# A graph kernel on one core: the last block's weights turned by TensorE, two groups per block of x, a norm split over three engines

## The chip, the cores and the metric

The kernel runs on one core of a Trainium2 chip. The metric is the device time of one execution in microseconds; lower is better. Three runs of the kernel before gave 1567.46, 1568.14 and 1568.40 us (median 1568.14).

## What is computed

x has 3125 nodes of 256 features; 50000 edges (src, dst, weight), sorted by dst. Cut to what matters:

```python
h0 = segment_sum(weight[:, None] * x[dst], src, 3125) @ W0.T + b
x1 = layernorm(x + h0)
deg = maximum(segment_sum(1, dst), 1)
out = x1
for layer in range(5):
    agg = segment_sum(out[src], dst) / deg[:, None]
    out = relu((0.1 * x1 + 0.9 * agg) @ W1)
result = layernorm(x1 + out)
```

The segment sums run over the nodes. The kernel turns them into products with two dense matrices: the weighted adjacency (wadj) for the first step, and the adjacency of edge counts (adj) for the five layers.

## The kernel before, in words

**Tiling.** The nodes are padded to 25 blocks (NB) of 128; the last block has 53 real rows, of which 64 (HALF) are multiplied. Values are kept as sums of two fp16 numbers, a high and a low part (x_hi and x_lo, both in `xs`), so that fp16 matmuls give enough precision.

**Edge stage (to about 729 us).** For windows of 16 nodes TensorE multiplies one-hot rows into PSUM, and ScalarE and VectorE copy the columns to `adj` and `wadj`. When a block d of 8 windows is done, SP turns `wadj` with DMA transposes, in 8 pieces (PIECES: blocks of the result 0 to 3, 4 to 6, 7 to 9 and so on, by 3) into four slots `wadjT`, and TensorE multiplies piece after piece with `y` = x W0.T (`multiply_piece`, L965: three matmuls of 256 columns a block of the result). VectorE adds each pair of blocks from PSUM to `h` (`add_piece`, L751). The pieces of block 24 come last, after those of block 23. `y`, `wadj` and other things lie in memory that the layers use again.

**Norm.** VectorE then normalizes `h` in 5 groups of 5 blocks (`layernorm`: statistics L785 and L788, the variance to ScalarE for a square root, L583, then five small steps L794 to L799, then five scalings L801 in place). ScalarE copies each normalized block to fp16 (x_hi, L589), VectorE subtracts (x_lo, `x1_lo`, L808). SP stores x1 (L358). x0 = 0.1 x1, transposed, is made by TensorE (two f32 transposes a block, L1048), copied by ScalarE into a ring of five places (L596, after all groups of x_hi) and stored by SP, 25 stores (L354).

**Layers.** adj's columns are cut into 7 groups (NG) of 448 (GW). For each of 5 layers and each group, TensorE runs through all 25 blocks of x, four matmuls a block (two halves of the features by high and low part, 128x448, L1038), into one of two pairs of PSUM banks. VectorE multiplies with `inv`, adds x0T (L859, L861), splits it into high and low parts with ScalarE (L611, L867), and in the next group's run, at b == 8 (b == 14 for the second group), TensorE multiplies the result with W1 (`make_blocks`, L1012, six matmuls a block). These blocks become the next layer's x_hi (ScalarE, L615) and x_lo (VectorE, L873). The order on TensorE is written out by hand in that loop.

**Degrees.** In layer 0, VectorE sums the rows of each group of adj (`sum_blocks`, L814 and L816, 11 steps), TensorE multiplies the sum by ones (`sum_degrees`, L1000, three matmuls, at fixed b), and VectorE makes `inv` of it (`mean_factors`, L826 and L827).

**SP's queue** is in order: DMA transposes, the reload of a spilled part of adj (L347), W1 (L350), x1 stores, x0 stores, a wait for all of these, and then for each layer and group the load of x0T (after `mean_lo` of the group before, L369) and of `inv`.

## Time and profile before

| what | us |
|---|---|
| median of three runs | 1568.14 |
| lowest, highest | 1567.46, 1568.40 |
| profiled execution, its own time | 1569.72 |
| its span in the trace | 1568.0 |
| TensorE busy | 1419.0 |
| VectorE busy | 964.4 |
| ScalarE busy | 590.9 |
| GpSimd busy | 170.0 |

Engines are named PE (TensorE), PEld (its weight loads), DVE (VectorE), ACT (ScalarE), POOL (GpSimd) and SP (SyncE, which issues the DMAs). Times count from the start of the span. L965 is line 965 of the kernel. Clock is the share of full speed that TensorE was granted: 1.00 is 2.4 GHz, 0.50 is 1.2 GHz. Times of the profile are those of one execution.

### The profile page before, as it was taken

To read this page: it belongs to the slowest core of one execution; us is meant where nothing else is said; L and a number is where in the kernel's file an instruction comes from. 1 tells how busy PE (TensorE), PEld (TensorE's weight loads), DVE (VectorE), ACT (ScalarE), POOL (GpSimd) and SP (SyncE) were. 2 spreads that over 40 slices of the span, in tenths; PEclk is the share of its full clock that TensorE was granted. 3 is DMA by queue.
4 is the path that set the end of the run, shared out by engine and by line. 5 is a ranking of instruction groups with operands and counts; after the bars stand their busy time and mean duration, and the time that the engine had idled before them with its cause. 6 is when DMAs were issued, how large, how long until landed. Compare 5 with 4: busy or idle time off the path is not lost.

```text
span 1568.0 us, 31862 instructions
## 1 busy us (share of the span) xinstructions
PE 1419.0 (91%) x8398; PEld 798.7 (51%) x8399; DVE 964.4 (62%) x2947; ACT 590.9 (38%) x1667; POOL 170.0 (11%) x703
## 2 busy tenths in 40 slices
PE   3777899999999989898479999999999999999996
PEld 2422455555555555455244555555555555555553
DVE  6566799999999999998847765222222212223444
ACT  1567777777767667674231110111110101110000
POOL 2422222222221111110000000000000000000000
PEclk9999999999999999999589999999999999999998
DMA  3000233323334344445340000111110011131013
GB/s 107 1 0 16 76 64 59 60 59 65 70 69 78 70 75 80 76 85 92 121 126 25 25 25 18 36 36 36 36 36 26 29 36 36 36 117 38 18 36 100
DMA packets 195483, 85.88 MB, mean 55 GB/s; under 512 B 168175, under 2 KB 194019, under 8 KB 194950
## 3 DMA queue, kind: packets, MB, share of 16 engines
q1 hardware_dynamic: 195334, 84.25, 22.7%
q8 instruction: 50, 0.82, 0.2%
q14 instruction: 99, 0.81, 0.2%
HBM read 31.85 MB, written 11.40 MB: 28 GB/s over the span
## 4 chain that ended last, share of the span: by engine, by line
PE 70%; DVE 11%; issue 8%; ACT 6%; DMA 2%; ACTq 1%; DVEq 1%; POOLq 0%; POOL 0%; SPq 0%
PE ps L1038 42%; PE ps L945 6%; PE ps L1012 5%; PE ps L948 5%; PE ps L942 5%; PE ps L965 5%; DVE h L751 3%; ACT lo_rows L531 2%; ACT wadj L544 2%; ACT adj L547 1%; DVE lo_rows L736 1%; DMA wadjT<-wadj 1%; DVE key_rows L738 1%; PE ps L477 1%; DVE lo_rows L742 1%
## 5 line engine op out<-in xcount | busy, mean ns | idle before, releaser
L1038 PE MATMUL ps<-adj,xs 128*128 128x448 f16 x3500 | 679.0, 354 | 12.7 <-DVE xs L808 12.7
L1038 PEld LDWEIGHTS ps<-adj,xs 128*128 128x128 f16 x3500 | 344.0, 98 | 325.9 <-issue 17.9
L965 PE MATMUL ps<-y,wadjT 128*128 (+2 forms) x1875 | 245.3, 279 | 13.6 <-DMA wadjT<-wadj 3.9
L942 PE MATMUL ps<-key_rows,lo_rows 128*128 128x400 f16 x658 | 221.1, 336 | 29.0 <-DVE key_rows L738 19.2
L531 ACT ACTIVATE lo_rows<-lo_rows,scal 128x128 f16<-128x128 f16 x658 | 231.4, 398 | 29.9 <-DVE lo_rows L736 29.6
L945 PE MATMUL ps<-key_rows,lo_rows 128*128 128x400 f16 x658 | 222.0, 337 | 22.8 <-ACT lo_rows L531 12.4
L859 DVE TENSOR_TENSOR mean<-ps,inv 128x448 f32<-128x448 f32 x70 | 43.7, 625 | 310.9 <-PE ps L1038 306.7
L611 ACT ACTIVATE hT<-x0T 128x448 f16<-128x448 f32 x70 | 40.4, 577 | 488.6 <-DVE x0T L861 488.6
L948 PE MATMUL ps<-key_rows,lo_rows 128*128 128x400 f16 x658 | 220.4, 335 | 1.1 <-DVE lo_rows L742 0.2
L965 PEld LDWEIGHTS ps<-y,wadjT 128*128 128x128 f16 (+1 forms) x1875 | 178.2, 100 | 83.2 <-issue 25.3
L751 DVE TENSOR_TENSOR h<-ps,h 128x512 f32<-128x512 f32 (+1 forms) x325 | 204.5, 659 | 12.1 <-PE ps L965 12.1
L738 DVE TENSOR_SCALAR key_rows<-iota_key,scal 128x400 f16<-128x400 f16 x658 | 208.2, 316 | 0.2 <-issue 0.2
L442 POOL TENSOR_TENSOR scal<-tab,win_key 128x4 f32 (+1 forms) x658 | 146.1, 225 | 513.7 <-ACT lo_rows L531 329.6
L736 DVE TENSOR_SCALAR lo_rows<-iota_lo,scal 128x128 f16<-128x128 f16 x658 | 162.9, 248 | 55.6 <-PE ps L948 26.9
L544 ACT ACTIVATE wadj<-ps 128x400 f16<-128x400 f32 x196 | 98.8, 504 | 161.4 <-PE ps L948 150.9
L534 ACT ACTIVATE lo_rows<-lo_rows,scal 128x128 f16<-128x128 f16 x329 | 129.4, 393 | 0.0
L724 DVE TENSOR_TENSOR wadj<-ps,wadj 128x400 f16<-128x400 f32 x196 | 111.3, 568 | 12.4 <-ACT wadj L544 11.2
L942 PEld LDWEIGHTS ps<-key_rows,lo_rows 128*128 128x128 f16 x658 | 64.2, 98 | 106.7 <-issue 50.4
L945 PEld LDWEIGHTS ps<-key_rows,lo_rows 128*128 128x128 f16 x658 | 64.2, 98 | 101.3 <-ACT lo_rows L531 71.5
L873 DVE SCALAR_TENSOR_TENSOR xs<-ps,xs 128x256 f16<-128x256 f32 x100 | 42.5, 425 | 110.4 <-ACT xs L615 110.4
L547 ACT ACTIVATE adj<-ps 128x400 f32 (+1 forms) x196 | 97.5, 498 | 0.0
L1012 PE MATMUL ps<-w1s,hT 128*128 128x256 f16 x750 | 89.1, 275 | 3.9 <-DVE hT L867 3.8
(119 smaller groups left out, 691.4 us busy)
## 6 DMA issues: line engine op xcount, KB each, us to landing
x0T<-x0T_scratch SPq DMA_DIRECT2D x35, 448.0 KB, 3.8
inv<-inv_scratch SPq DMA_DIRECT2D x28, 224.0 KB, 3.8
wadjT<-wadj SPq DMA_TRANSPOSE x200, 2.7
x_scratch<-h SPq DMA_DIRECT2D x5, 640.0 KB, 2.9
x0T_scratch<-x0T_ring SPq DMA_DIRECT2D x25, 128.0 KB, 2.1
h<-x_scratch SPq DMA_DIRECT2D x1, 3200.0 KB, 11.4
h<-in_x SPq DMA_DIRECT2D x1, 3072.0 KB
adj_scratch<-adj SPq DMA_DIRECT2D x1, 1600.0 KB, 5.7
```

The source lines that it names most:

```text
L442: nc.gpsimd.tensor_tensor(out=scal[:, s, q, :], in0=tab[:, chunk + q, :], in1=win_key[:, w, :], op=ALU.subtract).then_inc(scal_ready[s][q], 1)
L531: nc.scalar.activation(rows[:, q, 1, :], rows[:, q, 0, :], ACT.Copy, scale=scal[:, s, q, 2:3]).then_inc(wh_made[s][q], 1)
L544: nc.scalar.activation(wadj[slot][:, :, 0, bass.ds(column, WIN)], ps[:, WGT + side, 0:NB * WIN].rearrange("p (b j) -> p b j", j=WIN), ACT. ...
L736: nc.vector.tensor_scalar(rows[:, q, 0, :], iota_lo[:], scal[:, s, q, 1:2], None, ALU.is_equal).then_inc(lo_made[s][q], 1)
L738: nc.vector.tensor_scalar(key_rows[s][:, q], iota_key[:], scal[:, s, q, 0:1], None, ALU.is_equal).then_inc(key_made[s][q], 1)
L751: nc.vector.tensor_tensor(out=h[:, 2 * q:2 * q + n, :], in0=ps[:, L0B + q % 4, 0:n * D].rearrange("p (b c) -> p b c", c=D), in1=h[:, 2 * q ...
L942: nc.tensor.matmul(ps[:, CNT + side, 0:NB * WIN], lo_rows[s][:, q, 0, :], keys, start=first, stop=True, skip_group_check=True)
L945: nc.tensor.matmul(ps[:, WGT + side, 0:NB * WIN], lo_rows[s][:, q, 1, :], keys, start=first, stop=True, skip_group_check=True)
L948: nc.tensor.matmul(ps[:, WGT + side, 0:NB * WIN], lo_rows[s][:, q, 2, :], keys, start=False, stop=True, skip_group_check=True).then_inc(ro ...
L965: last = nc.tensor.matmul(to, wadjT[p % SLOTS][0:rows, b - PIECES[p][0], a, :], y[0:rows, d * 2 + c, :], start=(n == 0), stop=(n == 2))
L1012: last = nc.tensor.matmul(ps[:, ZL + b % NZL, 0:D], hT[:, k, a, at_:at_ + P], w1s[:, k, c, :], start=(n == 0), stop=(n == 3 * KC - 1))
L1038: last = nc.tensor.matmul(ps[:, AGG + n % 2 * 2 + k, 0:GW], xs[:, layer % 2, b, c, k * P:(k + 1) * P], adj[:, g * GH:(g + 1) * GH, b, :], ...
```

## The change

- **Turning.** SP's loop over d stops before the last block. TensorE transposes `wadj` of block 24 itself, 50 matmuls with an fp16 identity (`turn_piece`), in 8 pieces into the PSUM banks 0 to 3: pieces 0 to 3 behind pieces 3 to 6 of block 23, pieces 4 to 7 behind pieces 0 to 3 of block 24. ScalarE copies each piece to its slot of `wadjT`. GpSimd makes the identity (`identh_late`).
- **Norm.** `layernorm` is split into `statistics` and `scales`. VectorE does the statistics of groups 0 and 1, and the scales of group 0, between the additions of block 24 (behind p == 4 and p == 6). It scales no block: it makes rstd and shift = -mean * rstd, and ScalarE applies them twice a block, once to x_hi in fp16, once to `h` in place. GpSimd subtracts for x_lo.
- **x0.** ScalarE copies x0 blocks between its groups: 0 to 4 behind group 2, 5 to 14 behind group 3, 15 to 24 behind group 4. SP stores them in that order behind x1's groups. The load of x0T waits for the x0 blocks that it reads.
- **First layer.** For groups 0 and 1 TensorE takes each block of x once: eight matmuls, two on each weight tile, for b up to 21; the last three blocks are done for group 0, then for group 1. x0 is turned from b == 8 to b == 21, 25 blocks in 14 steps. The degree sums stand at b == 14 and 20, later ones at b == 23. The products of groups 0 and 1 stand in group 2's run, at b == 8 and b == 17. `inv` has two buffers, and VectorE makes both groups' sums in advance.

The diff, cut to its core:

```diff
-            for d in range(NB):
-                sp.wait_ge(wgt_copied, count(wgt_copied, min((d + 1) * WPB, NWU)))
+            for d in range(NB - 1):
+                sp.wait_ge(wgt_copied, count(wgt_copied, (d + 1) * WPB))
...
             for n in range(NB // G):
-                sp.wait_ge(x1_ready, n + 1)
+                sp.wait_ge(x_hi, (n + 1) * G)
                 sp.dma_start(x1_dram[:, n * G:(n + 1) * G, :], h[:, n * G:(n + 1) * G, :]).then_inc(x1_stored, 16)
-            for b in range(NB):
-                store_x0T(b)
-
-            for j in range(XR):
-                sp.wait_ge(x0_stored[j], 16 * (NB // XR))
-            sp.wait_ge(x1_stored, 16 * (NB // G))
+                for b in x0_copies(n):
+                    store_x0T(b)
...
+            pool.wait_ge(l0_done, count(l0_done, (NB - 3) * NB))
+            nc.gpsimd.tensor_copy(identh_late[:], identf[:]).then_inc(ident_made, 1)
+            for b in range(NB):
+                pool.wait_ge(x_hi, b + 1)
+                nc.gpsimd.tensor_tensor(out=xs[:, 0, b, 1, :], in0=h[:, b, :], in1=xs[:, 0, b, 0, :],
+                                        op=ALU.subtract).then_inc(x_lo, 1)
...
+            def scale_blocks(n):
+                act.wait_ge(x1_scaled, n + 1)
+                for b in range(n * G, (n + 1) * G):
+                    nc.scalar.activation(xs[:, 0, b, 0, :], h[:, b, :], ACT.Identity, bias=shift[:, b:b + 1],
+                                         scale=rstd[:, b:b + 1])
+                    nc.scalar.activation(h[:, b, :], h[:, b, :], ACT.Identity, bias=shift[:, b:b + 1],
+                                         scale=rstd[:, b:b + 1]).then_inc(x_hi, 1)
...
+            for p, blocks in enumerate(PIECES):
+                act.wait_ge(wadj_turned, p + 1)
...
+                nc.scalar.activation(wadjT[p % SLOTS][0:HALF, 0:len(blocks)], turn_places[p % 4][:, 0:len(blocks)],
+                                     ACT.Copy).then_inc(wadjT_copied, 1)
...
+            EARLY = 2
+            for n in range(EARLY):
+                deviation(n + 1, G)
+            act.wait_ge(l0_done, count(l0_done, NB * NB))
             for n in range(NB // G):
-                deviation(n + 1, G)
...
+                scale_blocks(n)
+                if n + EARLY < NB // G:
+                    deviation(n + EARLY + 1, G)
+                copy_x0(x0_copies(n))
...
+            def scale_group(n):
+                blocks = norm_group(n)
+                scales(blocks, n + 1)
+                part = slice(blocks[0], blocks[-1] + 1)
+                nc.vector.scalar_tensor_tensor(out=shift[:, part], in0=mean_var[:, part, 0], scalar=-1.0, in1=rstd[:, part],
+                                               op0=ALU.mult, op1=ALU.mult).then_inc(x1_scaled, 1)
+            for p in range(WPB):
+                add_piece(NB - 1, p)
+                if p in (4, 6):
+                    n = p // 2 - 2
+                    dve.wait_ge(l0_added, count(l0_added, (NB - 1) * NPAIR + PAIRS[p][-1] + 1))
+                    statistics(norm_group(n), n + 1)
+                    if n > 0:
+                        scale_group(n - 1)
...
+            for n in range(normed_groups, NB // G):
+                scale_group(n - 1)
+                statistics(norm_group(n), n + 1)
...
+            for g in range(2):
+                sum_blocks(g)
+                mean_factors(g)
...
             for p in range(n - 2, WPB):
                 multiply_piece(NB - 2, p)
+                if 0 <= p - (WPB - 1 - AHEAD) < AHEAD:
+                    turn_piece(p - (WPB - 1 - AHEAD))
             for p in range(WPB):
                 multiply_piece(NB - 1, p, HALF)
+                if p + AHEAD < WPB:
+                    turn_piece(p + AHEAD)
...
+            def turn_x0(b):
+                pe.wait_ge(x_hi, b + 1)
+                if b >= 2:
+                    pe.wait_ge(x0_copied, b - 1)
...
+            LAG, APART = 8, 3
+            turned_x0 = 0
+            for b in range(NB - APART):
+                pe.wait_ge(x_lo, b + 1)
+                aggregate(0, b, (0, 1))
...
+                while b >= LAG and turned_x0 * (NB - APART - LAG) < (b - LAG + 1) * NB:
+                    turn_x0(turned_x0)
+                    turned_x0 += 1
+                if b == 14:
+                    sum_degrees(0)
+                if b == 20:
+                    sum_degrees(1)
...
             for layer in range(LAYERS):
-                for g in range(NG):
+                for g in range(2 if layer == 0 else 0, NG):
                     n = layer * NG + g
-                    if n >= 2:
-                        pe.wait_ge(meant, 2 * (n - 1))
+                    pe.wait_ge(meant, 2 * (n - 1))
                     for b in range(NB):
...
+                        if layer == 0 and b == NB - 2:
+                            sum_degrees(g)
+                        if b == 8:
+                            pe.wait_ge(mean_lo, 2 * n if n > 2 else 2)
...
+                            make_blocks(*divmod(n - 1 if n > 2 else 0, NG))
+                        if n == 2 and b == 17:
+                            pe.wait_ge(mean_lo, 4)
+                            make_blocks(0, 1)
```

## Rows read from the trace of the kernel before

**Rows 1.** The page's head, and the engines of its chain of waits.

```profile
span 1568.0 us, 31862 instructions
...
PE 70%; DVE 11%; issue 8%; ACT 6%; DMA 2%; ACTq 1%; DVEq 1%; POOLq 0%; POOL 0%; SPq 0%
```

**Rows 2.** Windows by stage: from:to, length, busy of PE, PEld, DVE, ACT, POOL; clock; DMA.

```profile
740.50:756.70 16.20, 16.18 (x75) 10.57 (x75) 8.23 (x12) 0.00 (x0) 0.00 (x0) 0.50 0.70 187
756.70:769.30 12.60, 0.00 (x0) 0.00 (x0) 11.22 (x48) 4.37 (x11) 0.00 (x0) 0.50 0.15 60
...
774.50:791.80 17.30, 0.00 (x0) 0.00 (x0) 16.27 (x64) 5.60 (x19) 0.00 (x0) 0.58 0.25 104
791.80:797.90 6.10, 6.04 (x20) 3.44 (x21) 5.86 (x13) 1.44 (x5) 0.00 (x0) 0.50 0.39 118
...
834.60:838.20 3.60, 0.08 (x2) 0.05 (x2) 3.33 (x6) 0.00 (x0) 0.00 (x0) 1.00 0.00 0
...
866.30:1068.00 201.70, 201.70 (x1157) 113.01 (x1156) 92.35 (x147) 24.60 (x54) 0.00 (x0) 1.00 0.10 31
```

**Rows 3.** The chain of waits in order of time: start, length, what.

```profile
732.95 4.09 DMA wadjT<-wadj
...
737.26 3.20 DMA wadjT<-wadj
...
750.91 7.09 DMA w_raw<-in_L_gnn_W
...
798.92 0.22 PE ps L1048 x2
799.14 0.76 PE ps L1038 x4
...
862.12 0.57 PE ps L1000 x3
```

**Rows 4.** Timeline of TensorE: start, length, line, operation, count, idle before and its releaser.

```profile
827.96 2.14 PE L1012 MATMUL ps<-w1s,hT 128*128 128x256 f16 x18
...
838.74 11.68 PE L1038 MATMUL ps<-adj,xs 128*128 128x448 f16 x52
850.26 2.78 PE L1012 MATMUL ps<-w1s,hT 128*128 128x256 f16 x24
...
862.52 10.00 PE L1038 MATMUL ps<-adj,xs 128*128 128x448 f16 x52
```

**Rows 5.** Timeline of VectorE.

```profile
752.24 0.69 DVE L751 TENSOR_TENSOR h<-ps,h 128x512 f32<-128x512 f32 x1 [0.59 <-PE ps L965]
...
757.38 1.67 DVE L785 BATCH_NORM_STATS2 stat<-h 128x6 f32<-128x256 f32 x5
...
760.21 0.19 DVE L794 RECIPROCAL ln<-ln 128x5 f32<-128x5 f32 x1 [0.46 <-ACT ln L583]
...
761.23 1.71 DVE L801 TENSOR_SCALAR h<-h,mean_var,rstd 128x256 f32<-128x256 f32 x5
...
793.79 6.56 DVE L816 TENSOR_TENSOR halves_sum<-halves_sum,adj 128x896 f16<-128x896 f16 x10
...
820.98 2.95 DVE L827 RECIPROCAL inv<-inv 128x448 f32<-128x448 f32 x1
823.96 0.62 DVE L859 TENSOR_TENSOR mean<-ps,inv 128x448 f32<-128x448 f32 x1
```

**Rows 6.** Timeline of ScalarE.

```profile
758.02 0.63 ACT L579 ACTIVATE w1s<-w_raw 128x512 f16<-128x512 f32 x1 [29.46 <-DMA w_raw<-in_L_gnn_W]
...
762.97 1.64 ACT L589 ACTIVATE xs<-h 128x256 f16<-128x256 f32 x5 [2.79 <-DVE h L801]
```

**Rows 7.** Groups of GpSimd's instructions.

```profile
L425 POOL TENSOR_TENSOR h<-h,bias 128x256 f32<-128x256 f32 x25 | 18.1, 727 | 39.1 <-PE ps L466 37.9
```

**Rows 8.** DMA issues: SP's timeline, and the page's row (KB each, us to landing).

```profile
820.09 0.58 SPq L369 DMA_DIRECT2D x0T<-x0T_scratch  x1
...
x0T<-x0T_scratch SPq DMA_DIRECT2D x35, 448.0 KB, 3.8
```

More of the change, by code:

```diff
@@ L206, in gnn_resnorm_kernel, with x0_copies @@
     NPAIR = (NB + 1) // 2
+    turn_places = [ps[0:HALF, bank, :].bitcast(F16).rearrange("p (b h c) -> p b h c", h=2, c=P) for bank in range(4)]
+    def x0_copies(n):
+        return range(max(n - 2, 0) * G, (n - 1) * G if n < NB // G - 1 else NB) if n >= 2 else range(0)
     PAIRS = [[q for q in range(NPAIR) if min(2 * q + 1, NB - 1) in blocks] for blocks in PIECES]
@@ L341, in _ @@
                     ).then_inc(wadjT_ready[p % SLOTS], 16)
-                if d < NB - 1:
-                    for i in range(SLOTS):
-                        sp.wait_ge(wadjT_ready[i], 32 * (d + 1))
-                    sp.sem_inc(wadj_free, 1)
+                for i in range(SLOTS):
+                    sp.wait_ge(wadjT_ready[i], 32 * (d + 1))
+                sp.sem_inc(wadj_free, 1)
             sp.wait_ge(adj_spilled, 16)
@@ L368, in _ @@
                         sp.wait_ge(mean_lo, 2 * (layer * NG + g))
+                    else:
+                        sp.wait_ge(w1_split, 1)
+                    if layer == 0:
+                        for b in range(min((g + 1) * GW // P + 1, NB)):
+                            if b >= g * GW // P:
+                                sp.wait_ge(x0_stored[b % XR], 16 * (b // XR + 1))
                     sp.dma_start(x0T[:], x0T_dram[:, :, g * GW:(g + 1) * GW]).then_inc(x0T_loaded, 16)
@@ L585, in _ @@
[L585 to L597 removed]
+                nc.scalar.activation(ln[:, n % 2, 1, 0:blocks], ln[:, n % 2, 0, 0:blocks], ACT.Sqrt).then_inc(std_ready, 1)
@@ new lines, in scale_blocks, with copy_x0 @@
+            def scale_blocks(n):
[5 more added lines that the diff above has]
+                                         scale=rstd[:, b:b + 1]).then_inc(x_hi, 1)
+            def copy_x0(blocks):
+                for b in blocks:
+                    act.wait_ge(x0_turned, b + 1)
+                    if b >= XR:
+                        act.wait_ge(x0_stored[b % XR], 16 * (b // XR))
+                    nc.scalar.activation(x0T_ring[:, b % XR], ps[:, X0B[b % 2], 0:D].rearrange("p (k c) -> p k c", k=KC),
+                                         ACT.Copy, scale=ALPHA).then_inc(x0_copied, 1)
@@ L777, in _, with statistics @@
                 add_piece(NB - 2, p)
-            for p in range(WPB):
-                add_piece(NB - 1, p)
-            def layernorm(blocks, n):
+            def statistics(blocks, n):
                 w = len(blocks)
@@ L803, in layernorm @@
                 return last
-            def x1_lo(n):
-                for b in range(n * G, (n + 1) * G):
-                    dve.wait_ge(x_hi, b + 1)
-                    nc.vector.tensor_tensor(out=xs[:, 0, b, 1, :], in0=h[:, b, :], in1=xs[:, 0, b, 0, :],
-                                            op=ALU.subtract).then_inc(x_lo, 1)
             def sum_blocks(g):
@@ L858, in _ @@
                             dve.wait_ge(meant, 2 * n + k)
-                        link(nc.vector.tensor_tensor(out=mean[:], in0=ps[:, AGG + n % 2 * 2 + k, 0:GW], in1=inv[:],
+                        link(nc.vector.tensor_tensor(out=mean[:], in0=ps[:, AGG + n % 2 * 2 + k, 0:GW], in1=inv[n % 2][:],
                                                      op=ALU.mult))
@@ L1015, in make_blocks, with aggregate @@
                     last.then_inc(out_done, 1)
+            def aggregate(layer, b, groups):
+                for k in range(KC):
+                    for c in range(2):
+                        for g in groups:
+                            n = layer * NG + g
+                            last = nc.tensor.matmul(ps[:, AGG + n % 2 * 2 + k, 0:GW], xs[:, layer % 2, b, c, k * P:(k + 1) * P],
+                                                    adj[:, g * GH:(g + 1) * GH, b, :],
+                                                    start=(b == 0 and c == 0), stop=(b == NB - 1 and c == 1),
+                                                    skip_group_check=True)
+                    if b == NB - 1:
+                        last.then_inc(agg_done, 1)
```

142 lines of the change are left out of this document (71 added, 71 removed).

## The prediction, made before the changed kernel was run

> **What bounds the kernel now.** I read the page's head and its chain first [rows 1]: the span is 1568.0 us, and 70% of the chain is TensorE, so time goes only where TensorE stands still, runs at the slow clock, or has less to do. Then the windows by stage [rows 2]. From 866.3 us on, TensorE is busy without a gap at full clock, and the change leaves that work as it is. What the change touches lies between the end of the edge windows (729 us) and 866.3 us, where group 2 of the first layer ends: the last row of TensorE's timeline [rows 4] starts at 862.52 with that group's last 20 matmuls, 3.8 us at 0.19 each (10.00 us for 52). In that stretch three things are to be seen. The last block of the edge matrix waits for its DMA transposes (landed at 740.5) [rows 3], and its 75 matmuls take 16.18 us, 0.216 us each, at a granted clock of 0.50 [rows 2]. TensorE then stands for 12.6 us while VectorE normalizes alone, does three blocks of x, and stands again for 17.3 us, because ScalarE copies its first x0 blocks only after all five groups. The rest of group 0 begins at 791.8 and at the slow clock. Last, it waits 3.6 us for the second sum of halves, after which the clock is down for a while: 52 matmuls took 11.68 us where the same row later shows 10.00.
>
> The profiled execution took 1569.72 us by its own clock, 1.6 above the median of the runs (1568.14). Sums are made against 1569.72 and shifted by 1.6 at the end.
>
> **Until the first x_lo.** The transposes of the last whole block still land at 737.0 [rows 3], and its matmuls end at 738.2 as before. Of the turns on TensorE, four pieces go in front of that (26 instructions, beside the wait for the DMA) and four after it (24). No row shows an fp16 turn of this kind; from below it costs nothing (in the wait), from above the 0.11 us of an f32 one [rows 3], and I take 0.08, so 0.5 us for each of the four. ScalarE's eight copies out of PSUM were not there before: at most 1 us each (512 columns of w1 took 0.63, five copies of 256 columns 1.64 [rows 6]), beside TensorE's 1 us of a piece, ScalarE idle otherwise. VectorE now carries the path. Its add takes 0.64 us of a pair with PE-bound gaps of 0.59 now [rows 5]. If the clock stays at full rate, the eighth pair is added at 738.2 + 16 blocks at 0.33 + 4 turns at 0.5 + 0.65 = 746.1. Then statistics of group 0, 2.35 us (757.38 to 759.73, before the 0.46 of waiting) [rows 5], three adds (1.95), statistics of group 1 (2.35), and five small steps and one more of 0.2 us (760.21 to 761.23 are five) [rows 5] = 1.2: the first group's scales stand at 754.0. GpSimd's copy of the identity falls into idle time long before. The adj and w1 loads follow the DMA transposes on SP's queue; the w1 load landed 7.1 us after its issue [rows 3], so at 745 now, before it is wanted. ScalarE's scaling with two per-partition operands isn't in the trace: below, the plain copy's 0.33 us; above, the 0.63 of a copy twice as long; two more operands to fetch can't double it, and I take 0.40, near the copy of the same length [rows 6]. GpSimd's subtraction is bounded by its f32 bias addition of the same size, 0.73 us [rows 7], from below 0.5, from above 1.5; I take 0.75. First x_lo: 754.0 + 0.8 + 0.75 + 0.1 = 755.7.
>
> The doubt is the clock. The 64-row matmuls stood at 0.50 for 16.2 us though TensorE was busy throughout [rows 2]; they had started slow. Now they start fast, after continuous work. If they stay fast, the above holds; if the clock falls in their middle, x_lo comes 1 us later; if they are slow from the start, about 5 us. I take 0.5 us more: **756.2**, where the trace has 769.3. The Trainium skill (TensorE: Matmul & The Clock Gate, Part 1, What's actually happening) says that sustained activity releases the throttle; by that rule the old stretch should have become fast, and this trace disagrees with it for 64 rows.
>
> **From there to the end of group 2.** TensorE's work at full clock is the same as before: 300 matmuls at 0.189 = 56.8; 25 pairs of x0 turns at 0.22 = 5.4 [rows 3]; three degree sums at 0.57 = 1.7 [rows 3]; the products of the first two groups, 18 (to 24 as 2.78 us [rows 4]) and 24, at 0.11 = 4.6. Sum 68.5. Sharing a block between two groups does not shorten this, since each matmul still streams 448 columns; it makes each block of x worth 1.5 us instead of 0.76, so that the supply (ScalarE 0.8, GpSimd 0.75 a block) keeps ahead. On top:
> - Slow start: TensorE has stood some 5 us; before, it ran 6.1 us at 0.50 after the 17.3 us gap [rows 2]. Of about 5.3 us half is lost: 2.6.
> - ScalarE's order. It scales group 3 only after x0 copies 0 to 4, and group 4 only after 5 to 14. While it scales (10 at 0.40 = 4.0 us), TensorE's x0 turns find both banks taken. In block 11 the eighth turn waits for a copy that comes after the scaling: 4.5 us from there, less the 1.5 us of a block's matmuls, 3.2 lost. In block 17 the same with one more block of cover: 1.4.
> - VectorE sums the halves of both groups in advance (ten steps in 6.56 and one more, 7.2 us each) [rows 5]. Between the degree sum at block 14 and that at block 20 lie 3.6 us of reciprocal and 7.2, against some 12 us of TensorE: nothing.
> - Group 2 reuses group 0's banks, so it waits for both of group 0's means. Those wait for the load of x0T, which SP issues behind all 25 x0 stores. (SP's five x1 stores now wait for ScalarE instead of VectorE and stand between the x0 stores; each is due before the x0 copies behind it exist, so they hold up nothing.) The last copy falls beside the last turn; issue 0.6, landing 3.8 [rows 8], then 2.7 for two multiplies and adds (0.62 each) [rows 5], against 4.5 us of TensorE: 2.9 lost.
> - The sum of halves for group 2 stands on VectorE behind group 1's four blocks, made at block 17. From there 2.6 + 0.8 + 7.2 = 10.6 us until the degree sum at block 23, which TensorE reaches after 2.6 + 4.5: 3.5 lost. This is the old 3.6 us stall, moved.
> - After the old stall the clock fell, for 1.7 us of loss [rows 4]. Three stalls are now of about that length. I take one and a half falls: 2.8. From below none, from above three, 5.5.
> Sum: 756.2 + 68.5 + 2.6 + 4.6 + 2.9 + 3.5 + 2.8 = 841.1, against 866.3: **25.2 us less**.
>
> Afterwards: from degree sum to the products it takes 3.66 (reciprocal with its scaling) + 4.0 (823.96 to 827.96) = 7.66 us [rows 4, 5], and TensorE has 10 blocks, 7.57, since the degree sum moved to block 23; 0.1 us in each of four groups, 0.4. The second inv buffer changes no wait in the later layers: its load still stands behind x0T's. Result: 1569.7 - 25.2 + 0.4 = 1544.9 for the profiled execution, **1543.3** for the median.
>
> **A shared port.** VectorE's sum of halves for group 1 (from about 791 us) meets the last GpSimd subtractions (789 to 793). The trace has no moment where the two engines read like this, so it bounds nothing; if each of up to four VectorE steps waited for one subtraction of 0.73, it would be 3 us, of which 2 are covered. The Trainium skill (SBUF — State Buffer, Who interferes with whom) says that VectorE with two SBUF inputs and GpSimd reading SBUF shut each other out for whole instructions. By that the sum would be 1 us higher, or more if the small scale steps suffer too.
>
> **Rivals.**
> A. The forecast, 1539 to 1548: chance 0.50.
> B. The order costs nothing: ScalarE's scaling is as short as its copy and turns never find the banks taken. Without the 4.6 and half of the falls: 1537. For it: bounds of 0.33; against: the order in the code. Chance 0.20.
> C. The clock: 64-row work slow from the start (+4.5) and a fall after each stall (+2.7): 1550. For it: the 16.2 us at 0.50; against: it had been idle before. Chance 0.15.
> D. VectorE and GpSimd wait for each other, in the sum of halves and in the small scale steps as well: 20 steps by half a subtraction (0.36) are 7 us on VectorE, of which all but 3 to 6 lie ahead of TensorE's need: 1546 to 1549. The Trainium skill's page on SBUF, cited above, is for it. Chance 0.09.
> E. Slower: GpSimd becomes the bound. All x_lo of the first layer now come from it, one by one. Up to 1.9 us a block (755.5 + 25 blocks + 4.5 against the end of group 1 at 808) nothing happens; each 0.1 beyond costs 2.5 us, and from 2.9 us on the change loses. At 3.0 it gives 1571. For it: this operand mix isn't in the trace; against: 0.73 of the bias addition. Chance 0.03.
> F. It doesn't do what it says: x1's groups aren't ready sooner since VectorE's additions still end the block, and ScalarE with twice the work eats the rest; within 0.2% of before (3 us). Chance 0.03.
>
> **Numbers.** The likeliest is 1543. The range, 1535 to 1551, takes in A, B and C and most of D. What a measurement of this kernel can tell from no change is about 0.2%, 3 us; faster has A to D, 0.94.
>
> **What would show it.** The 75 matmuls of 64 rows should end by 750 at clock 1.0, or 1 to 5 us later at 0.5. The first matmul on xs should start at 755 to 757, and the last of group 1 at 807. Waits on TensorE should be seen at block 11 (ScalarE x0 copy, 3 us), at the start of group 2 (VectorE's mean, behind the x0T load) and before the third degree sum (3.5 us). Group 2 should end near 841; from there both traces must have the same length. It is wrong if GpSimd's subtraction takes over 1.5 us, if ScalarE loads tables between its functions, or if the last 700 us differ by more than 1 us.

## The result, and the profile after

| kernel | median us | lowest to highest | ratio to before (95% interval) |
|---|---|---|---|
| before | 1568.17 | 1567.46 to 1568.40 | |
| changed | 1554.5 | 1550.12 to 1558.07 | 0.9913 (0.9897 to 0.9929) |

The change makes the kernel 13.7 us faster, where 24.8 were forecast: the median lies 3.5 us above the range that was given. The profiled execution of the changed kernel took 1556.30 us (span 1554.4), 1.8 above its median, and is 13.4 us shorter than that of before. The changed kernel's four runs lie 8 us apart, so a difference of 2 to 4 us between the medians of two variants is not clear by itself.

The page's head and its chain, to be set beside [rows 1]:

```profile
span 1554.4 us, 32013 instructions
...
PE 70%; DVE 11%; issue 8%; ACT 6%; ACTq 1%; DMA 1%; DVEq 1%; POOLq 0%; POOL 0%; SPq 0%
```

The shares say nothing of where the time went. The windows by stage do (columns as in [rows 2]):

```profile
738.20:749.90 11.70, 10.47 (x99) 8.03 (x99) 8.66 (x22) 5.27 (x8) 0.00 (x0) 1.00 0.31 124
749.90:756.40 6.50, 0.27 (x3) 0.00 (x1) 6.09 (x25) 2.16 (x5) 0.67 (x1) 0.66 0.00 0
756.40:762.40 6.00, 5.97 (x17) 2.44 (x18) 5.42 (x25) 5.82 (x14) 3.89 (x6) 0.52 0.27 109
779.00:782.90 3.90, 0.11 (x2) 0.04 (x1) 0.00 (x0) 3.90 (x10) 2.65 (x5) 0.97 0.07 20
782.90:786.40 3.50, 3.50 (x12) 1.83 (x13) 0.00 (x0) 0.49 (x2) 0.32 (x1) 0.55 0.86 297
790.20:794.00 3.80, 0.07 (x1) 0.00 (x0) 0.00 (x0) 3.80 (x10) 2.55 (x5) 0.85 0.06 16
794.00:799.70 5.70, 5.64 (x18) 3.12 (x19) 3.79 (x3) 0.95 (x3) 0.39 (x1) 0.50 0.53 184
816.10:819.40 3.30, 0.03 (x1) 0.00 (x0) 2.51 (x5) 0.58 (x1) 0.00 (x0) 1.00 0.00 1
819.40:827.20 7.80, 7.76 (x33) 3.67 (x34) 1.15 (x2) 0.58 (x1) 0.00 (x0) 0.78 0.21 59
843.30:846.80 3.50, 0.00 (x0) 0.00 (x0) 3.29 (x6) 0.00 (x0) 0.00 (x0) 1.00 0.00 0
846.80:856.70 9.90, 9.88 (x44) 4.76 (x45) 7.24 (x8) 1.15 (x2) 0.00 (x0) 0.83 0.03 3
856.70:1554.40 697.70, 682.33 (x3889) 381.05 (x3887) 235.77 (x479) 74.09 (x164) 0.00 (x0) 0.99 0.13 40
```

These rows show three things: the 75 matmuls of 64 rows, with 24 turns between them, now run at clock 1.00 in 11.7 us where they took 16.2 at 0.50 [rows 2]; then one long wait, and a slow start of the layers; and after that four waits of 3.3 to 3.9 us, each of them followed by a stretch in which the clock is at 0.50 for all or part of the time (0.55, 0.50, 0.78 and 0.83 on average over the rows). The last row begins with the products of group 2. The same 3889 matmuls lay in 872.40 to 1568.00 before:

```profile
872.40:1568.00 695.60, 680.65 (x3889) 380.95 (x3887) 235.78 (x479) 74.08 (x164) 0.00 (x0) 0.99 0.13 40
```

So 15.7 us are won up to that point, and 2.1 are given back behind it. TensorE's timeline names who ended the waits:

```profile
738.22 1.47 PE L1035 MATMUL ps<-y,wadjT 64*128 64x256 f16 x12 [0.88 <-DVE h L795]
...
756.43 16.60 PE L1110 MATMUL ps<-adj,xs 128*128 128x448 f16 x72 [6.26 <-POOL xs L483]
...
782.89 0.66 PE L1122 MATMUL ps<-identf,h 128*128 128x128 f32 x2 [3.79 <-ACT x0T_ring L618]
...
794.05 0.66 PE L1122 MATMUL ps<-identf,h 128*128 128x128 f32 x2 [3.79 <-ACT x0T_ring L618]
...
819.44 7.91 PE L1110 MATMUL ps<-adj,xs 128*128 128x448 f16 x32 [3.31 <-DVE x0T L928]
...
846.82 0.55 PE L1088 MATMUL ps<-halves_sum,ones_layers 128*128 128x448 f16 x2 [3.53 <-DVE halves_sum L858]
```

ScalarE's timeline at the first of them (L618 copies x0, L608 and L610 scale), and SP's row for the first x0T load:

```profile
777.18 0.38 ACT L618 ACTIVATE x0T_ring<-ps 128x256 f32<-128x256 f32 x1 [1.29 <-PE ps L1122]
777.46 0.59 ACT L608 ACTIVATE xs<-h,shift,rstd 128x256 f16<-128x256 f32 x1
...
781.88 0.59 ACT L610 ACTIVATE h<-h,shift,rstd 128x256 f32<-128x256 f32 x1
782.38 0.64 ACT L618 ACTIVATE x0T_ring<-ps 128x256 f32<-128x256 f32 x2
```

```profile
812.73 0.58 SPq L385 DMA_DIRECT2D x0T<-x0T_scratch  x1
```

Ten scalings fill 777.46 to 782.38, 0.49 us each, and TensorE's next x0 turn waits for the copy behind them. One statement ahead of the prediction is wrong, and the prediction worked with it: `x0_copies` gives 0 to 4, then **5 to 9**, then **10 to 24**, not 5 to 14 and 15 to 24. So the second wait comes at block 14 instead of 17.

### The profile page after: what moved, and what is told of

Its sections match the earlier page's. It is cut to its first block, busy times and chain, and to the rows that moved or that the text cites. A ratio compares the mean times of both kernels' runs of the same rounds, so it can differ in the third digit from the quotient of the medians.

```text
span 1554.4 us, 32013 instructions
## 1 busy us (share of the span) xinstructions
PE 1419.1 (91%) x8448; PEld 796.9 (51%) x8449; DVE 949.9 (61%) x2902; ACT 612.7 (39%) x1700; POOL 186.9 (12%) x729
## 4 chain that ended last, share of the span: by engine, by line
PE 70%; DVE 11%; issue 8%; ACT 6%; ACTq 1%; DMA 1%; DVEq 1%; POOLq 0%; POOL 0%; SPq 0%
PE ps L1110 40%; PE ps L1012 6%; PE ps L1100 5%; PE ps L1015 5%; PE ps L1009 5%; PE ps L1035 5%; DVE h L795 3%; ACT lo_rows L556 2%; ACT wadj L569 2%; DVE lo_rows L780 1%; ACT adj L572 1%; DVE key_rows L782 1%; PE ps L502 1%; DVE lo_rows L786 1%; DVE inv L869 1%
## 5 line engine op out<-in xcount | busy, mean ns | idle before, releaser
L1035 PE MATMUL ps<-y,wadjT 128*128 (+2 forms) x1875 | 238.7, 273 | 11.9 <-DVE h L795 4.7
L1035 PEld LDWEIGHTS ps<-y,wadjT 128*128 128x128 f16 (+1 forms) x1875 | 174.1, 98 | 77.7 <-issue 27.1
```

The lines of the kernel that those rows point to most:

```text
L1035: last = nc.tensor.matmul(to, wadjT[p % SLOTS][0:rows, b - PIECES[p][0], a, :], y[0:rows, d * 2 + c, :], start=(n == 0), stop=(n == 2))
```

## The experiments

The changed kernel is the base except where another is named. Each is compared with runs of the kernel before on the same chip (medians 1568.2 to 1569.3). The edge stage ahead does not end at the same moment in each execution: block 24's matmuls begin at 738.22 in the changed kernel's trace, at 740.36 in e6's and at 737.26 in e13's. Where two traces are compared below, "from block 24 on" counts from there.

| run | what | median us | ratio (95% interval) |
|---|---|---|---|
| e1 | x0 copies last | 1546.3 | 0.9861 (0.9846 to 0.9876) |
| e2 | four stalls filled | 1547.6 | 0.9870 (0.9855 to 0.9885) |
| e3 | x0T load early | 1550.7 | 0.9886 (0.9871 to 0.9901) |
| e4 | before, waits filled | 1566.8 | 0.9985 (0.9976 to 0.9994) |
| e5 | e1 and e3 | 1542.1 | 0.9835 (0.9815 to 0.9856) |
| e6 | e5, halves sooner | 1537.9 | 0.9807 (0.9786 to 0.9827) |
| e7 | turned by DMA | 1561.7 | 0.9956 (0.9943 to 0.9969) |
| e8 | no sharing | 1554.6 | 0.9920 (0.9898 to 0.9942) |
| e9 | e6, no sharing | 1545.0 | 0.9849 (0.9834 to 0.9864) |
| e10 | e6, start filled | 1537.1 | 0.9800 (0.9786 to 0.9813) |
| e11 | e6, group 0 sooner | 1535.2 | 0.9784 (0.9770 to 0.9799) |
| e12 | copies as read | 1552.2 | 0.9897 (0.9880 to 0.9913) |
| e13 | e9, degree sums moved | 1537.1 | 0.9796 (0.9783 to 0.9810) |
| e14 | e11, one root early | 1541.5 | 0.9819 (0.9806 to 0.9832) |

**e1: x0 copies behind all scaling.**

```diff
-        return range(max(n - 2, 0) * G, (n - 1) * G if n < NB // G - 1 else NB) if n >= 2 else range(0)
+        return range(NB) if n == NB // G - 1 else range(0)
-            LAG, APART = 8, 3
+            LAG, APART = 13, 3
```

> The changed kernel, with ScalarE's x0 copies all behind its fifth scaled group (instead of behind groups 2, 3 and 4), and TensorE's x0 turns from block 13 on instead of 8. Theory (the order on ScalarE costs two stalls of 3.79 us on TensorE, and each drops the clock for another 1.7 to 3.0 us, 12.3 us in all): both stalls gone, no clock fall before group 2, some 2 us of short waits in the denser turns, so 1544 us where the changed kernel has 1554.5. Rival (the stalls only move, since ScalarE must do the same work before TensorE's turns can end): within 2 us of 1554.5, with a wait of 6 us or more on the x0 copies at block 13. Second rival (the clock is lost anyway at other waits): 1548 to 1550, stalls gone but clock still at 0.50 for some 5 us there.

Measured 1546.3. TensorE's waits between 738 and 900 us, by who ended them (total, times, longest):

```profile
PE ps L1110 <- DVE x0T L928: 3.7, 1, 3.7
PE ps L1088 <- DVE halves_sum L858: 3.5, 1, 3.5
PE ps L1122 <- ACT x0T_ring L618: 2.6, 7, 0.5
```

Two waits of 3.79 have become seven of at most 0.5. The first theory holds. The medians differ by 8.2 us where it named 10.5, but it had taken its stalls from the profiled execution, which is 1.8 above the median; the profiled executions differ by 10.0 (1556.30 and 1546.27). That the stalls only move, since ScalarE must do the same work, is refuted: no wait for a copy is over 0.5 us. The edit also lets TensorE's turns begin later (LAG), and no run has one of the two without the other.

**e2: the stalls filled with work that nobody reads.**

```diff
+                    if turned_x0 in (7, 12):
+                        fill(18, 7)
...
+                    if n == 2:
+                        fill(15, 7)
                     pe.wait_ge(meant, 2 * (n - 1))
...
+                        if n == 2 and b == NB - 2:
+                            fill(16, 2)
```

> The changed kernel with matmuls that nobody reads, of 448 columns at 0.189 us, put on TensorE just ahead of its four stalls: 18 before the eighth and before the thirteenth x0 turn, 15 before group 2, 16 before the degree sum of group 2. They last 2.8 to 3.4 us, a little less than the stalls, so they take no time if the stalls stay as they are. Theory (idle of over 3 us drops the clock, 8.4 us lost after the four stalls in the profiled run): no clock fall after any of them, 1547 us, and a narrower spread of the runs. Rival (the slow matmuls after a stall come from something else than idle time): the clock falls all the same, 1554 to 1556. Rival (the fill delays what the stalls wait for): 1560 or more.

Measured 1547.6: 67 more matmuls, and 6.9 us less (8.9 between the profiled executions, 8.4 expected). Timeline of TensorE behind two of the fills:

```profile
782.55 0.41 PE L1122 MATMUL ps<-identf,h 128*128 128x128 f32 x2 [0.39 <-ACT x0T_ring L618]
782.79 1.68 PE L1110 MATMUL ps<-adj,xs 128*128 128x448 f16 x8
...
814.70 6.23 PE L1110 MATMUL ps<-adj,xs 128*128 128x448 f16 x32 [0.40 <-DVE x0T L928]
```

The turn ends its wait at the same distance from the layers' start as in the changed kernel (26.4 and 26.5 us), but the eight matmuls behind it take 1.68 us, where the changed kernel's took 3.03, and 32 take 6.23 instead of 7.91. So the slow matmuls do come from the standing still, and what a stall costs is itself and the clock behind it.

**e3: the first x0T load issued behind the 17th store.**

```diff
                 for b in x0_copies(n):
                     store_x0T(b)
+                    if b == 16:
+                        sp.wait_ge(w1_split, 1)
...
+                        sp.dma_start(x0T[:], x0T_dram[:, :, 0:GW]).then_inc(x0T_loaded, 16)
```

> The changed kernel with the first load of x0T issued on SP's queue behind the 17th x0 store instead of behind the 25th (it needs blocks 0 to 3 alone). Theory (group 2 waits 3.3 us for group 0's means, these for the load of 3.8 us behind all stores, and the clock falls after it for 1.9 us): the means follow the second inv at 813.5, TensorE waits under 1 us at group 2, 1549 to 1550 us. Rival (another wait ends there, VectorE's inv of group 1 and its two means): group 2 starts at 817 or later instead of 819.4, a gain of 1 to 2 us, 1553.

Measured 1550.7, a wait of 0.2 us at group 2 in place of 3.3. The theory holds in the trace; the gain is 3.8 us where 4.5 to 5.5 were named, and the intervals of e3 and of the changed kernel overlap slightly.

**e4: the kernel before, its waits for the transposes filled.**

```diff
+                if p == WPB - 1:
+                    pe.wait_ge(cnt_copied, count(cnt_copied, NWU))
+                    fill(6)
                 multiply_piece(NB - 2, p)
+            fill(10)
```

> The kernel before, with unread matmuls of 512 columns (0.216 us each at full clock) put into TensorE's two waits for the DMA transposes at the end: 6 before the last piece of block 23 and 10 before block 24. Nothing else is changed. Theory (a 64-row matmul keeps a fast clock fast and a slow clock slow): the 75 matmuls of 64 rows run at 1.00 and take 8.2 to 10 us instead of 16.2, VectorE's additions follow, and the kernel takes 1561 to 1562 us where it took 1568.2. Rival (64 rows pull the clock down by themselves within some us): half of that, 1564 to 1566. Rival (the clock was low for a cause other than the waits): 1568.

Measured 1566.8, in the second rival's neighbourhood by its time, but by its trace most of the slow stretch is gone and the gain was lost elsewhere. Three windows (columns as in [rows 2]), the last nine of the 75 matmuls and TensorE's first matmul on xs, and the chain of waits ahead of it:

```profile
740.50:744.00 3.50, 3.44 (x30) 2.74 (x30) 2.61 (x4) 0.00 (x0) 0.00 (x0) 1.00 0.70 136
744.00:748.00 4.00, 3.46 (x27) 2.31 (x27) 3.16 (x6) 0.00 (x0) 0.00 (x0) 1.00 0.77 149
748.00:752.00 4.00, 2.93 (x18) 1.76 (x18) 2.89 (x7) 0.00 (x0) 0.00 (x0) 0.72 0.94 261
```

```profile
749.39 1.77 PE L965 MATMUL ps<-y,wadjT 64*128 64x256 f16 x9 [0.19 <-DMA wadjT<-wadj]
766.91 1.65 PE L1046 MATMUL ps<-adj,xs 128*128 128x448 f16 x4 [15.75 <-DVE xs L808]
```

```profile
748.48 7.08 DMA w_raw<-in_L_gnn_W
```

The 75 matmuls start at 1.00 and end near 751 instead of 756.7. They do not keep that clock to their end: it fell at 749.8, in the last nine, which take 1.77 us where nine take 1.15 at full clock, though no wait among the 75 was over 0.25 us. So the first theory holds for 9.3 us, and the rival of the 64 rows, that they pull the clock down by themselves, is not refuted. The load of W1, behind the transposes on SP's queue, lands only at 755.6. ScalarE's copy of it stands ahead of its first square root, as does a table load of 1.28 us, so VectorE, ready at 754.2, stands still for 3.5 us until that root. Of 5.5 us, 2.4 arrive at the first x_lo. The changed kernel's earlier W1 load is therefore part of what it wins. A kernel before with that copy behind the root was not run.

**e5 and e6: the orders together.** e5 is e1 with e3. e6 puts VectorE's sum of halves for group 2 ahead of group 1's x_lo:

```diff
+                    if n == 1:
+                        dve.wait_ge(meant, 4)
+                        sum_blocks(2)
                     blocks = [b for b, _ in group_blocks(g)]
...
-                        if n == 2 and b == 17:
+                        if n == 2 and b == 21:
```

> The changed kernel with both orders altered: ScalarE's x0 copies behind all five scaled groups (run e1) and the first x0T load behind the 17th x0 store (run e3). Theory (the stalls are independent): 1546.3 less the 3.7 us of waiting at group 2 that e1 still showed and the 1.9 us of its clock fall, 1541 us; of the late stalls only that before group 2's degree sum is left. Rival (with the earlier x0 turns gone, the stores come so densely that the load waits in the queue all the same): 1545 to 1546.

> Run e5 with VectorE's sum of halves for group 2 put ahead of group 1's x_lo blocks, and TensorE's products of group 1 moved from block 17 to block 21 of group 2. Theory (the 3.5 us stall before group 2's degree sum comes from the order on VectorE, and the clock falls behind it): stall under 1 us, 4.5 us less than e5, 1536 to 1537. Rival (the stall moves to the products of group 1, which now wait for x_lo): a wait of 2 to 4 us there, 1539 to 1542.

Measured 1542.1 and 1537.9. In e6's timeline of TensorE two waits are left at and in group 2:

```profile
809.84 6.23 PE L1117 MATMUL ps<-adj,xs 128*128 128x448 f16 x32 [0.21 <-DVE x0T L932]
...
830.29 0.83 PE L1107 MATMUL ps<-w1s,hT 128*128 128x256 f16 x6 [0.45 <-DVE xs L947]
```

The three steps add up nearly as the theory has it (8.2, 4.2 and 4.2 us, each with its share of the clock). The rival's wait at the products is there, but is 0.45 us.

**e7: the last block turned by DMA transposes again.** SP's loop takes all d, and ScalarE's copies and TensorE's turns are gone:

```diff
-            for d in range(NB - 1):
+            for d in range(NB):
...
-                if p + AHEAD < WPB:
-                    turn_piece(p + AHEAD)
```

> The changed kernel with the last block's weights turned by SP's DMA transposes again, as before; all else as changed. Theory (turning on TensorE spares 2.3 us of waiting, keeps the clock fast through the 64-row matmuls, which saves 8, and lets the adj and w1 loads start early): the 75 matmuls end at 756 to 757 at clock 0.50, w1 lands at 758, the first x_lo comes at 762 to 764 instead of 756.4, so 1561 us. Rival (VectorE's additions and statistics bound that stretch, TensorE has slack): 1556 to 1558.

Measured 1561.7. The window of the 75 matmuls, and the chain's row for W1:

```profile
741.00:757.10 16.10, 16.10 (x75) 10.91 (x75) 10.36 (x25) 0.00 (x0) 0.00 (x0) 0.50 0.70 187
```

```profile
751.39 7.07 DMA w_raw<-in_L_gnn_W
```

The old 16.1 us at 0.50 are back, W1 lands at 758.5, and the layers start at 763.9 instead of 756.4. The turning is worth about 7 us of the change's 14. Three things go into it, and the run does not separate them: the matmuls start 2.8 us later, behind the transposes (741.0 against 738.2), they take 4.2 us longer, and W1 lands so late that VectorE, with its statistics done, waits 1.8 us more for ScalarE's first square root.

**e8, e9 and e13: without the sharing.** TensorE takes all blocks for group 0, then all for group 1.

```diff
-                aggregate(0, b, (0, 1))
+                aggregate(0, b, (0,))
...
+            for b in range(NB):
+                if b == 14:
+                    sum_degrees(1)
+                aggregate(0, b, (1,))
```

> The changed kernel without the sharing: TensorE takes all 25 blocks for group 0, x0 turns in it as before from block 8 on, then all 25 for group 1; degree sums at block 20 of the first pass and block 14 of the second. Theory (the new supply gives a block of x in 0.98 us, near TensorE's 0.76 for one group, and x0's turns start sooner in a pass of half the length, so the sharing buys nothing and makes the x0 copies, their stores and the x0T load late): TensorE stalls in the first pass for 10 to 13 us on x0 copies and x_lo, then runs the second pass without a wait; group 1 ends at 806 to 810 instead of 816, group 2 starts with no wait for x0T, 1540 to 1544 us. Rival (sharing is what hides the supply): the first pass starves, group 1 ends after 820, 1558 us or more.

> Run e6 (all three orders altered) without the sharing: TensorE takes the 25 blocks for group 0, then the 25 for group 1, with the x0 turns spread over the second pass. Theory (with the x0 copies out of ScalarE's way the sharing still buys nothing: 25 blocks are scaled in 25.2 us, so the first pass ends near 781.5 us whether or not it is shared, and the second pass with its turns takes 25): group 2 starts at 806 to 809 where e6 has 809.8, 1535 to 1538 us. Rival (the sharing is worth its keep once the stalls are gone): group 2 starts at 813 or later, 1541 us or more.

> Run e9 (one group a pass on top of e6's orders) with group 0's degree sum at block 2 of the second pass and group 1's at block 18. Theory (sharing buys nothing): no wait on the sum of halves; the first pass ends at 781 to 783 us, group 2 starts at 807 to 810 where e6 has 809.8, 1536 to 1539 us. Rival (sharing pays, since it keeps TensorE off the supply while the supply comes): group 2 starts at 813 or later, 1541 us or more.

e8 measured 1554.6, the same as with sharing, and against its expectation: group 2 needs no wait for x0T, but the x0 copies cost more, as TensorE reaches the turns before ScalarE is free. The row of its waits that stands first (total, times, longest):

```profile
PE ps L1122 <- ACT x0T_ring L618: 11.7, 3, 4.5
```

e9 measured 1545.0, which would have spoken for the sharing, but it had a wait of its own making (TensorE's timeline):

```profile
782.50 0.93 PE L1095 MATMUL ps<-halves_sum,ones_layers 128*128 128x448 f16 x2 [5.91 <-DVE halves_sum L861]
```

e13, the same with the degree sums moved out of the way, measured 1537.1. e6 has 1537.9; the intervals overlap. Group 2 starts at 807.23 where e6 has 809.84, but from block 24 on that is 70.0 us against 69.5. With the orders right, sharing a block between two groups is worth nothing that was measured.

**e10: e6 with 26 unread matmuls in the wait for the first x_lo.**

```diff
+            for _ in range(26):
+                nc.tensor.matmul(ps[:, 0, 0:GW], ones16_layers[:], adj[:, 0:GH, 0, :], start=True, stop=True)
```

> Run e6 with 26 unread matmuls of 448 columns (4.9 us at full clock) in TensorE's wait of 6.3 us for the first x_lo. Theory (that wait drops the clock, and the first 5 to 6 us of the layers run at 0.50, 3 us lost): clock 1.00 from the first block on, start still at 756.4, but the first blocks then wait for x_lo in part; 1535 us where e6 has 1537.9. Rival (the supply of x_lo, 0.98 us a block with gaps at the groups, is what the slow blocks were hiding): the clock stays up and the time is within 1 us of e6.

Measured 1537.1, 0.8 below e6, with overlapping intervals: unclear. The clock was 1.00 from the start on, but TensorE then came too early to its x0 turns at block 13, and the longest wait for a copy there grew from 0.3 to 2.0 us. That wait did not cost the clock. From its waits between 738 and 900 us:

```profile
PE ps L1129 <- ACT x0T_ring L621: 4.0, 7, 2.0
```

**e11 and e14: group 0's scales sooner.**

```diff
-                if p in (4, 6):
-                    n = p // 2 - 2
+                if p in (3, 6):
+                    n = p // 3 - 1
...
+                if p == 5:
+                    scale_group(0)
```

e14 has EARLY = 1 on top.

> Run e6 with VectorE's statistics of group 0 behind piece 3 of block 24 instead of piece 4, its scales behind piece 5, and the statistics of group 1 behind piece 6. Theory (the first x_lo waits for VectorE's statistics of group 1, which it doesn't need): TensorE starts the layers at 751.5 to 752.5 instead of 756.4, after a wait of 2 to 3 us, so the clock falls less often; 1531 to 1534 us. Rival (ScalarE may not write xs before TensorE's last product of block 24, and group 1's scales come no sooner): start at 753 to 754, a wait of 1 us at block 5, 1535 to 1536.

> Run e11 (group 0's statistics and scales sooner) with only the first square root ahead of ScalarE's first scaled group, the second behind it. Theory (in e11 ScalarE stood at the second square root, for group 1's statistics, until 754.6, though group 0's scales were there at 751.0): TensorE starts the layers at 752.5 to 753.5 after a wait under 2.5 us, the clock mostly stays up, 1530 to 1533 us. Rival (the scaled groups now come later one by one, each 1.3 us after its square root, and TensorE waits for x_lo at blocks 5 and 10): start as said, but waits of 2 us or more inside the pass, 1534 to 1537.

e11 measured 1535.2, but its layers started hardly sooner: at 756.72, from block 24 on 17.6 us against 18.2 in e6. VectorE's timeline has the last step of group 0's scales, ScalarE's the second root, and TensorE's the last 15 matmuls of block 24:

```profile
750.80 0.17 DVE L884 SCALAR_TENSOR_TENSOR shift<-mean_var,rstd 128x5 f32<-128x5 f32 x1
```

```profile
754.64 0.21 ACT L606 ACTIVATE ln<-ln 128x5 f32<-128x5 f32 x1 [6.08 <-DVE ln L834]
```

```profile
748.73 2.45 PE L1042 MATMUL ps<-y,wadjT 64*128 64x256 f16 x15 [0.65 <-DVE h L798]
```

ScalarE stands at the second root, for group 1's variance, while group 0 could be scaled. The median lies 2.7 us below e6's, and the intervals overlap. The traces show 1.7 of it: 0.6 at the start, and 1.1 in the first 112 matmuls (22.96 us against 24.05), as the clock came back sooner. It had fallen at 749.8, again among the 64-row matmuls: the 15 shown take 2.45 us, 1.83 in e14. e14 takes the root away and starts its layers at 754.27, after a wait of 2.5 us; from block 24 on that is 13.9 us, 3.7 sooner than e11. The clock fell in this wait all the same (0.57 from 756 to 760), and the 112 matmuls take 23.89 us where e10's take 21.36 at full clock. It is slower, 1541.5. TensorE's timeline, at the start and at its x0 turns:

```profile
754.27 23.89 PE L1117 MATMUL ps<-adj,xs 128*128 128x448 f16 x112 [2.49 <-POOL xs L486]
...
784.23 0.66 PE L1129 MATMUL ps<-identf,h 128*128 128x128 f32 x2 [5.63 <-ACT x0T_ring L621]
```

Each group's scaling now starts with ScalarE standing 1.5 us for its scales, so ScalarE ends later, and TensorE waits 5.6 us at the turns. The expectation's rival had this wait at x_lo; it is at the copies.

**e12: the copies split as the prediction had read them.**

```diff
+        return {2: range(0, 5), 3: range(5, 15), 4: range(15, NB)}.get(n, range(0))
```

> The changed kernel with the x0 copies split as the prediction had read them: 0 to 4 behind group 2, 5 to 14 behind group 3, 15 to 24 behind group 4 (the change has 5 to 9 and 10 to 24). Theory (the misread split accounts for part of the second stall, the mis-sized scaling of 4.9 us instead of 4.0 for the rest): first stall 3.8 us at block 11 as before; the second at block 17 instead of 14, 2.2 to 2.6 us long, with fewer clock falls; 1551 to 1553 us. Rival (the split does not matter, any stall of over 2 us costs the same through the clock): 1554 to 1555.

Measured 1552.2. The second wait is at block 17, where the prediction had it (TensorE's timeline):

```profile
799.36 0.41 PE L1122 MATMUL ps<-identf,h 128*128 128x128 f32 x2 [2.32 <-ACT x0T_ring L618]
```

It is 2.3 us long where 1.4 were forecast, and the eight matmuls behind it take 1.68 us: no clock fall after this one. The median is 2.3 us below the changed kernel's, with overlapping intervals; in the traces group 2 starts 77.3 us from block 24 on, against 81.2 in the changed kernel.

## Why the prediction was wrong

The mechanisms were those of the forecast, in its order: every wait that it named is in the trace, and of others only 0.9 us ahead of block 24, 1.2 inside it, and the old one of 3.8 us at the very end. The sizes were not. Up to the products of group 2 the prediction comes to 841.1 + 6.1 = 847.2 us, the trace has 856.8, 9.6 us more:

| term | forecast | measured | how measured |
|---|---|---|---|
| layers start | 756.2 | 756.4 | timeline |
| slow start | 2.6 | 3.0 | 72 matmuls in 16.60, less 13.6 |
| first wait for x0 copies | 3.2 | 3.8 | timeline |
| second wait for x0 copies | 1.4 | 3.8 | timeline |
| wait for x0T | 2.9 | 3.3 | timeline |
| wait for the sum of halves | 3.5 | 3.5 | timeline |
| clock behind the four waits | 2.8 | 8.4 | below |

- **Clock behind the waits: the step that failed.** "Three stalls are now of about that length. I take one and a half falls." There were four, and the clock was down behind each. From the chain of waits, here around the first two and the last (start, length, what):

```profile
782.89 0.66 PE ps L1122 x2
783.54 2.82 PE ps L1110 x8
...
794.72 1.12 PE ps L1088 x3
795.84 2.99 PE ps L1110 x8
...
846.82 0.74 PE ps L1088 x3
847.56 9.25 PE ps L1110 x40
```

  That is, 0.66 + 2.82 for what takes 0.22 + 1.51 behind the first (1.75 us); 0.66, 1.12, 2.99, 0.85 and 1.60 for 0.22, 0.57, 1.51, 0.44 and 1.51 behind the second (2.97); 7.91 for 6.05 (1.86); and 0.74 + 9.25 for 0.57 + 7.57 (1.85). Together 8.4. Some 0.2 of each is not the clock: behind a wait of 0.40 us and at full clock, e2's 32 matmuls take 6.23 us, not 6.05. e2 shows that it is the standing still that causes it: with the waits filled, these stretches run at full speed and the kernel takes 6.9 us less. The single row of before [rows 4] had the price nearly right, 1.7 in the text and 1.85 in its sum; four falls at 1.85 are 7.4. The error was to count falls as chances after having worked out waits as long as the one that had cost it. The other 1.0 is that a fall had no fixed price: of two waits of 3.79 us, the second cost more in the changed kernel (1.75 and 2.97), the first in e3 (1.9 behind the second, 3.1 behind the first, with the same code there).
- **Second wait for x0 copies.** The split of the copies was misread, so this wait was put at block 17 and given more cover. e12 has the split as read: 2.3 us there instead of 3.8 at block 14. The waits together came to 14.4 us, where 11.0 were forecast.
- **ScalarE's scaling** was put at 0.40 us and takes 0.49, the rows give 0.58 to 0.59 with the overlap. Ten of them are 4.9 us, not 4.0. That is e12's 0.9 us over the forecast at block 17; at block 11 it is 0.6, where the forecast's own "4.5 us from there, less the 1.5 us" makes 3.0 and not the 3.2 that it took. GpSimd's subtraction took 0.67, against 0.75.
- **The 64-row matmuls.** The forecast left open whether they keep a fast clock. In the changed kernel they do, 1.00 through 11.7 us, with 24 turns of 128 rows among them. Without turns they kept it for 9.3 us in e4, and it then fell under them; so it did in e11, behind a wait of 0.65 us. From a slow start they stayed at 0.50 through 16 us, before and in e7. So they did not bring the clock up, and whether they hold it is not shown beyond these stretches. The Trainium skill (TensorE: Matmul & The Clock Gate, Part 1, What's actually happening) has activity as what releases the throttle; here 16 us of it did not.
- **The first x_lo** was right to 0.2 us, with some luck. The eighth addition ended at 746.6 (746.1 forecast), the scales stood at 754.35 (754.0), and from there to the first matmul it took 2.1 us (1.65). The 0.5 us set aside for the clock was not needed, and covered most of this.
- **Behind group 2** 0.4 us of loss was forecast and 2.1 came (697.7 against 695.6 us for the same 3889 matmuls). From one group's products to the next it takes 21.7 us where it took 21.45, some 1 us over the four groups left. The last 24 products took 5.30 us where they took 4.31, the other 1.0. This one is no effect of the change: behind the same wait of 3.75 us, with the same code, they took 5.3 in e1, e4, e7, e9, e11, e12 and e14, and 4.1 to 4.3 in the other seven. The forecast called it a sign of being wrong if the last 700 us differed by more than 1 us, and it came. Its other two did not: GpSimd's subtraction took 0.67 us, and ScalarE's one table load, 1.28 us at 746.1, fell where ScalarE had nothing else to do.
- **Sharing.** The text held that it "makes each block of x worth 1.5 us instead of 0.76, so that the supply keeps ahead". That is true and was worth nothing: e8 and e13.
- **Rivals.** B (the order costs nothing, 1537) did not happen. That e6 comes to its number is chance: e6 also takes away the waits for x0T and for the sum of halves, which B kept. C was half right: the 64-row work was fast, the clock fell after every stall; its price for that, 2.7 us more, was counted for three stalls. D: VectorE's small steps are longer beside a subtraction of GpSimd, the same step 0.16 us alone and 0.56 beside one. VectorE's timeline of the changed kernel, and GpSimd's first subtraction:

```profile
753.58 0.16 DVE L841 TENSOR_TENSOR ln<-ln 128x5 f32<-128x5 f32 x1
...
755.74 0.56 DVE L841 TENSOR_TENSOR ln<-ln 128x5 f32<-128x5 f32 x1
```

```profile
755.62 0.67 POOL L483 TENSOR_TENSOR xs<-h,xs 128x256 f16<-128x256 f32 x1 [31.99 <-ACT h L610]
```

The step of 755.74 ends at 756.30, just as the subtraction ends at 756.29. The Trainium skill (SBUF — State Buffer, Who interferes with whom) states this exclusion, and the trace agrees with it. But only later groups' scales are hit, which TensorE does not wait for; the sums of halves (from 771.4 and from 799.4) run while GpSimd has nothing to subtract. E did not happen (0.67 us a block), nor did F.

**What the change's parts are worth.** The turning on TensorE about 7 us (e7). The rest, about 7, is what remains for the norm on three engines and the copies between its groups, net of the four waits and their clock; no run takes these apart. Sharing: nothing (e8, e13). Three changes of order alone are worth another 16.6 us (e6: 1537.9, ratio 0.9807). e11, the fastest, is at 1535.2.

## What to carry to other kernels

When a wait of TensorE is worked out to be as long as one that a row of the same trace shows to have cost the clock, add that price to the sum as certain, not as a chance: all four waits of 3.3 to 3.8 us cost it here, and so did every other wait of over 3.1 us in the layers of all fourteen runs. Of some shorter ones, those of 2.0 us (e10), 2.3 (e12) and 2.9 (e8) did not, and that of 2.5 us in e14, close behind the 64-row matmuls, did. On an engine with a fixed order, ask of each piece of work who waits for it next: ScalarE had the time for copies and scaling, and 8 us hung on which came first. And when a change lets an engine arrive sooner (e8, e10, e14), name what it arrives at: each time most of the gain was lost at the next wait. An engine with a fixed order can also stand at work that nobody needs yet: in e4 and e7 ScalarE waited for W1 ahead of a square root that the whole norm needed.

## What the runs showed of the hardware

- Matmuls of 64 rows, one behind the other, did not bring the clock from 0.50 to 1.00 in 16.1 us (e7), and did not hold it at 1.00 either: it fell after 9.3 us of them in e4, with no wait over 0.25 us among them. With 24 turns of 128 rows in between, it was 1.00 over 11.7 us (changed kernel).
- Behind equal waits of 3.79 us the fall of the clock cost 1.75 and 2.97 us in one execution; behind an equal wait of 3.75 us the last 24 products took 4.1 to 5.3 us in sixteen traces.
- Work that nobody reads can make a kernel faster: 67 matmuls more, 6.9 us less (e2).
- An f16 turn of 128x64 on TensorE takes 0.075 us at full clock (six in 0.45 us of the chain), and ScalarE's copy of 768 f16 columns out of PSUM 0.80 us.
- A scaling with two per-partition operands on ScalarE follows its like every 0.49 us, where a plain copy of the same size took 0.33 [rows 6].
